# Moving one elementwise product from GpSimd to VectorE in the statistics-correction stage of a four-layer graph network

## The diff under test

The product `sqdiff = diff * both` leaves GpSimd's program and becomes the last instruction of VectorE's step. VectorE waits for its own `diff` and `both` before it. GpSimd's program is left with the gathers. The consumer, TensorE's weighted sum in the next step, is as before.

```diff
-            def squares(g):
-
-                pool.wait_ge(mm_read, K * g + 5)
-                pool.wait_ge(corr_mm, 2 * g)
-                nc.gpsimd.tensor_tensor(sqdiff[:, :, :], diff[:, :, :], both[:, :, :], ALU.mult).then_inc(sq_done, 1)
             step(0, 0)
             step(1, 1)
-            squares(0)
             with pool.Fori(2, G - 1, 2) as g:
                 step(g, 0)
-                squares(g - 1)
                 step(g + 1, 1)
-                squares(g)
             step(G - 1, 0)
-            squares(G - 2)
-            squares(G - 1)
...
                 nc.vector.tensor_tensor(diff[:, :, :], u1, base[:, :, :], ALU.subtract).then_inc(diff_done, 1)
                 nc.vector.tensor_tensor(both[:, :, :], u1, base[:, :, :], ALU.add).then_inc(mm_read, 1)
+                dve.wait_ge(diff_done, g + 1)
+                dve.wait_ge(mm_read, K * g + 5)
+                nc.vector.tensor_tensor(sqdiff[:, :, :], diff[:, :, :], both[:, :, :], ALU.mult).then_inc(sq_done, 1)
             each_step(dve, step)
```

## What the kernel has to compute

```python
N, E = (50000, 9375)
messages = softplus(edge_features @ W1 + b1) @ W2 + b2
aggregated = segment_sum(messages, row, num_segments=N)
combined = concatenate([node_features, aggregated], axis=-1)
updated = softplus(combined @ U1 + ub1) @ U2 + ub2
mu = mean(updated, axis=0)
var = var(updated, axis=0)
return (updated - mu) * rsqrt(var + EPS) * gamma + beta
...
x = layernorm(x + L0(x, edge_index, edge_attr))
x = layernorm(x + L1(x, src, dst))
x = layernorm(x + L2(x, edge_index, edge_type))
x = layernorm(x + L3(x, edge_index))
```

## Baseline

| | |
|---|---|
| median of 3 runs | 4304.19 us (4296.38 to 4305.72) |
| the profiled execution's own time | 4302.51 us |
| its span | 4300.8 us |
| TensorE busy | 2586.3 us (60%) |
| VectorE busy | 2542.0 us (59%) |
| ScalarE busy | 2002.8 us (47%) |
| GpSimd busy | 2395.7 us (56%) |
| mean DMA traffic | 119 GB/s |

### One profiled run, no edit

The page is one execution under the profiler, slowest core; times in us unless marked ns, Lnnn a source line. Parts: engine busy times, 40 slices in busy tenths (PEclk is TensorE's granted clock), DMA queues, the critical chain, the costliest instruction groups (busy, mean ns, idle before and its releaser), DMA issues. The chain is left out here.

```text
span 4300.8 us, 69122 instructions
## 1 busy us (share of the span) xinstructions
PE 2586.3 (60%) x17108; PEld 2051.1 (48%) x17108; DVE 2542.0 (59%) x9243; ACT 2002.8 (47%) x5105; POOL 2395.7 (56%) x1739
## 2 busy tenths in 40 slices
PE   2687885666566666765677777746666666322221
PEld 1455553444456666654556555535555555222221
DVE  3466663333377777776888888856666666323332
ACT  1344443333368888873444454535555555122221
POOL 1788886666423333334555555545666665266665
PEclk8899987888889998888988889977777778555555
DMA  8776764545466666644444444434444443122221
GB/s 292 174 166 157 165 159 101 149 146 150 126 163 152 163 164 159 155 122 116 111 110 110 110 110 110 110 63 96 92 94 92 95 92 74 37 52 57 57 56 38
DMA packets 475394, 510.12 MB, mean 119 GB/s; under 512 B 277164, under 2 KB 387020, under 8 KB 460141
## 3 DMA queue, kind: packets, MB, share of 16 engines
q1 hardware_dynamic: 220866, 410.45, 33.2%
q0 software_dynamic: 254400, 98.38, 14.9%
HBM read 247.29 MB, written 261.26 MB: 118 GB/s over the span
## 5 line engine op out<-in xcount | busy, mean ns | idle before, releaser
L1397 ACT ACTIVATE all_xb<-all_xb,l_bias,l_rstd 125x128 f32<-125x128 f32 x1600 | 658.8, 482 | 358.9 <-DVE l_bias L1538 358.2
L1208 POOL DMA_INDIRECT l_ga<-table,l_ids x500 | 608.9, 1218 | 307.5 <-issue 249.5
L1222 POOL DMA_INDIRECT table<-l_sums,l_rows x200 | 401.6, 2008 | 571.3 <-issue 374.4
L1397 ACT ACTIVATE l_xo<-l_xo,l_bias,l_rstd 125x128 f32<-125x128 f32 x800 | 329.4, 482 | 384.9 <-DVE l_bias L1538 384.8
L1331 PE MATMUL pm<-all_row,all_ones 128*125 128x512 bf16 x600 | 278.4, 464 | 310.7 <-ACT l_xT L1389 229.8
L1411 ACT ACTIVATE l_logv<-l_mv,all_eps 125x4 f32<-125x4 f32 x600 | 171.0, 285 | 487.1 <-DVE l_mv L1571 486.4
L1222 POOL DMA_INDIRECT table<-l_sums,l_lidx x100 | 199.6, 1996 | 327.9 <-issue 270.3
L1389 ACT COPY l_xT<-pt 128x500 f32<-128x500 f32 x575 | 321.1, 577 | 94.0 <-PE pt L1308 85.0
L1566 DVE BATCH_NORM_STATS2 l_st<-all_xb 125x6 f32<-125x128 f32 x1600 | 347.8, 280 | 0.0
L316 PE MATMUL pa<-l_msg,l_same 125*125 125x132 bf16 x800 | 203.9, 272 | 159.6 <-POOL l_rest L304 142.6
L1571 DVE BATCH_NORM_AGGREGATE l_mv<-l_st 125x2 f32<-125x6 f32 x2400 | 229.2, 158 | 118.2 <-DVE l_st L1566 73.7
(11 more groups left out here) (233 smaller groups left out, 6883.6 us busy)
## 6 DMA issues: line engine op xcount, KB each, us to landing
table<-all_zero SPq DMA_DIRECT2D x100, 1031.2 KB, 6.9
l_xs<-state SPq DMA_DIRECT2D x100, 448.0 KB
state<-l_xo SPq DMA_DIRECT2D x75, 448.0 KB
hidden<-p_dhid SPq DMA_DIRECT2D x100, 250.0 KB
all_hb<-hidden SPq DMA_DIRECT2D x100, 250.0 KB
p_dx<-in_x SPq DMA_DIRECT2D x25, 896.0 KB
all_xb<-in_x SPq DMA_DIRECT2D x100, 224.0 KB
out<-all_xb SPq DMA_DIRECT2D x100, 224.0 KB
```

The lines of the kernel that those rows point to most:

```text
L1208: pool.indirect_dma_start(out=ga[par][:, k, :], out_offset=None, in_=m.table[phase - 1][:, :], in_offset=index(ids[par][:, k:k + 1].bitcas ...
L1222: pool.indirect_dma_start(out=m.table[phase][:, :], out_offset=index(at), in_=sums[par][:, j, :], in_offset=None, compute_op=ALU.add).then ...
L1397: last = nc.scalar.activation(o[:, j, :], o[:, j, :], ACT.Identity, bias=bias[:, n, j:j + 1], scale=rstd[:, n, j:j + 1])
```

## A guess before measuring

No engine was taken to be full in the correction stage; late index loads were to limit GpSimd's gathers. A gain of 4 us there and 1 us at the last step gave 4299 us, range 4284 to 4308.

## Timing with the edit

Slower: a run takes 0.56% more time than it did.

The changed kernel takes 4326.11 us (median of 4 runs, 4320.18 to 4327.57) against 4303.39 us for the kernel before, measured again beside it: a ratio of 1.0056, 95% interval 1.0041 to 1.0070. It is slower by about 23 us. The profiled execution took 4326.63 us, its span is 4324.9 us.

The account below looks back on a forecast made before the run.

Parts of the forecast that it names:

- GpSimd's wait would not be gained: Correction stage: most of GpSimd's 90.3 us in 11 waits stays, as SyncE loads the next gathers' indices behind hidden-tile stores.
- 0.4 to 0.8 us per pair would be gained at the start of the gathers: Correction stage: the gathers start 0.4 to 0.8 us earlier once in a pair; 12 times 0.6 is 7 us.
- the 4 us counted for it: Correction stage: what remains of 7 us from earlier gathers after some is lost at their landing, where TensorE waits.
- VectorE's product would cost nothing: Correction stage: VectorE's added multiply, about 0.7 us, fits the 1.79 us it idles behind the sum until ScalarE releases it.
- the stage would be the whole account: Only the correction stage was counted: 4 us from its gathers and 1 us at its last step.
- The strongest way to a slower end: Correction stage: product delays softplus chain or hidden stores' release; 25 times 0.68 us is 17 us, 4321 us; slower 0.07.

## Afterwards

### Why the prediction was wrong

The main cause of the outcome: the change makes VectorE's program ten instructions longer ahead of the loop of another stage, the second layer's, and that loop, whose code is the same, then waits longer for its instructions. Ten instructions further on, the second layer took 866.0 and 864.8 us in two traces of the changed kernel, 851.1 us before. Eleven inert memsets in the old kernel, which make the same ten instructions, gave 867.7 us there and a ratio of 1.0057 (1.0035 to 1.0080), with the correction stage untouched; the changed kernel's ratio was 1.0056 (1.0041 to 1.0070). With the change kept and eleven instructions fewer elsewhere ahead of that loop, which puts the loop within one instruction of its old place, the second layer took 848.5 us and the whole kernel 1.0006 (0.9994 to 1.0018) of the old one. GpSimd's program, which the change makes shorter, can't be the cause: it was untouched in the kernel with eleven memsets, which lost the time, and it was the shorter one in the kernel with the code put back, which did not. Nor is it the clock: TensorE's mean granted clock in the second layer was 0.91 of full speed before and 0.90 in the changed kernel.

Point by point:

- **That GpSimd's wait would not be gained, because the indices come late: right.** The prediction said that the gathers of the step two ahead need indices that SyncE loads only behind the hidden stores, so that of a wait of 8 us little would go. The wait stayed: 11.79 us ahead of the gather in the timeline, once per pair of steps, where a wait of 7.76 us, the multiply of 1.26 us and 0.70 us of handover had stood before.
- **That 0.4 to 0.8 us per pair would be gained at the start of the gathers: wrong.** The indices were estimated to land no later than about 1.75 us behind the issue of their second load. The first gather followed the issue of the first load after a mean of 3.10 us in ten pairs before, and 3.19 us after: the indices, not the multiply, set the start already. The estimate had no row for the landing of the indices; the row that it had, the 0.70 us without a releaser ahead of the gather, fitted either reading. The gathers of the other step of a pair did start earlier, a median of 3.5 us behind their load instead of 4.6 us, but the stage did not get shorter. No gain of the 4 us counted for it shows.
- **That VectorE's product would cost nothing: right.** It took 0.69 us, and in the pair shown VectorE was still idle for 1.01 us behind it, where it had been idle for 1.79 us.
- **That the stage would be the whole account: the step that failed.** The sum went over the correction stage alone, 455 us of 4301. It held no term for code that only moves, though the change makes one engine's program longer ahead of every later stage; in the second layer alone that cost 14 to 15 us (866.0 and 864.8 us against 851.1 us). The strongest way to a slower end that the prediction named, the product delaying the softplus chain by 17 us in all, is not what happened, although the size is similar.

What the correction stage itself lost or gained is too small for these traces. The untouched stage took 455.5, 462.0, 457.3 and 459.6 us in four traces, the changed one 461.9, 458.2 and 459.7 us. A pair of steps had a mean of 35.5 to 35.7 us untouched and 35.7 to 36.0 us changed, which would be at most 0.5 us for a pair, 6 us in all; with the code at the old place the whole kernel is within 0.2% of the old one.

That VectorE stops for its own code is read from five things; rows are counted here in VectorE's instructions behind the branch that ends a turn of the second layer's loop.

- Nothing that the profile shows releases the stop. Of the three signals that the stopped sum waits for in the changed kernel, the last had come 2.5 to 5.1 us before it started, in ten turns.
- In the kernel before, the stop falls in the middle of one repeated instruction that waits for nothing.
- It moves instruction by instruction with what is put ahead of the loop: it is at row 16 with one instruction fewer, at row 15 with none more, at row 6 with nine and at row 5 with ten.
- 127 instructions more bring it back to row 16, where it is with one fewer.
- The records of code transfers don't say for which engine they are, but their times fit: the instruction that ends the second stop starts 1.3 to 1.7 us after a transfer of 8192 bytes on the queue q14 is through, in each of ten turns in each of the eight traces.

The same records show why the stop is dearer at row 5 than at row 15. That transfer starts 7.0 us behind the branch before and 7.1 us in the changed kernel, and the stop ends 8.9 and 9.0 us behind it (means of ten turns). The code comes at the same time; what differs is how many instructions are still to do when it comes. At row 5 the stop stands ahead of the sum that begins a unit, so the sum and its statistics wait; at row 15 the sum is done and three of its four statistics too. Thirty rows behind the branch VectorE was 11.1 us on before, 13.0 us in the changed kernel, 12.3 us with ten memsets, 13.2 us with eleven and 10.9 us with 128.

The loop is 303 of VectorE's rows long, two steps in each turn. Between 2100 and 2800 us the transfers of code on that queue number 50 in either kernel, all of 8192 bytes (one of 16 KiB on another queue comes to them in the changed kernel), so the longer stop is not more code. The queue's line in the DMA view of the stretch (packets, MB, share of the 16 engines) is the same in the kernel before and the changed one:

```profile
q14 instruction: 50, 0.41, 0.2%
```

The Trainium skill, "Runtime: NRT & Kernel Launch", section "Instruction fetch mechanics", says that an engine's instruction memory holds only two blocks, is filled strictly in order, and that a taken branch to code outside them stalls the engine until it is fetched. The traces agree as to the branch: there is a stop directly behind it in every version, with a mean of 2.2 to 2.9 us, and the second one, 2.2 to 4.5 us, a few instructions later. The Trainium skill gives blocks of 16 KiB, or 256 instructions. Here the transfers are of 8192 bytes, and a shift by 127 instructions already restored the old state, so for this engine the measurement speaks for half of that. The Trainium skill also calls the cost of a block's boundary mostly hidden. In a straight program no run here shows it otherwise; in this loop the second stop had a mean of up to 4.5 us.

Not all of the 23 us is in the second layer. The two first traces differ by 5.4 us ahead of the correction stage, in code that lies where it lay; the changed kernel's other trace has 721.9 us there, against 721.2 before, so that much is spread between executions. The rest of the kernel with eleven memsets is slow in its trace as well (829.0 us from the correction stage to the second layer, against 818.0 us); TensorE's mean granted clock in that stretch was 0.85 in that trace and 0.88 before, and TensorE was busy for 554.5 us against 540.2 us, which would fit, but nothing was run on it. And with 128 memsets in the old kernel the second layer took 848.5 us, no longer than before, while the whole kernel took 11 us more (4309.26 against 4298.17 us); 3.4 us of them are the memsets, the rest stays open.

### What to carry to other kernels

A change to one stage also moves the code of every stage behind it on that engine; where a later loop stops for its code in each turn, as this one of 303 instructions does, a shift of a few instructions can cost more than the change was meant to save. So set two traces side by side over the whole span before explaining a difference by the stage that was edited, look for waits with no releaser that repeat once for each turn of a loop, and, if there are some, repeat the measurement with inert instructions in the old kernel, counted in the trace and not in the source. And a wait that ends at a handover is not yet a gain: what the next instruction needs beside it, here the indices, has to be seen to arrive earlier.

### What the runs showed of the hardware that was not expected

- One instruction of 59 ns, placed between two stages, made a later stage 8.7 us slower (859.0 to 867.7 us); 117 further ones made it 19.2 us faster (848.5 us). Each is one trace.
- VectorE stopped for 1.2 to 3.9 us between two equal instructions that wait for nothing, in nine of ten turns of a loop of 303 instructions. In the first and third layer, between 1250 and 1900 and between 2900 and 3600 us, its waits without a releaser add up to at most 3.8 us in the kernel before.
- The untouched correction stage varied by 6.5 us of 460 between traces of the same code (455.5 to 462.0 us), which is as much as the first comparison of the two traces seemed to show for the change.
